# Router logits moved into the FFN, the expert blocks two stages earlier, and the last part's loads placed in the stages before it

**Profiler page.** One profiled execution on the slowest core, in us unless ns is written; L12 is line 12 of the kernel. 1 busy time (PEld: TensorE's weight loads), 2 busy tenths in 40 slices (PEclk: granted clock), 3 DMA queues, 4 the chain that ended last, 5 costly groups with the idle time before them and its releaser, 6 DMA issues.

```text
span 2006.8 us, 22074 instructions; the slowest of 8 cores (1989.0 to 2006.8 us)
## 1 busy us (share of the span) xinstructions
PE 1219.6 (61%) x5795; PEld 553.2 (28%) x5795; DVE 1337.2 (67%) x1820; ACT 649.2 (32%) x1041; POOL 485.3 (24%) x344
## 2 busy tenths in 40 slices
PE   0157755764313129688778867954237998996228
PEld 0023322322101004333333333422113443442013
DVE  5799979994599866777677667636328444457723
ACT  1233423332121212333333333334215444445530
POOL 2211212121233223233323323241170000002326
PEclk9977877877757569898889888987668999998559
DMA  9668999995578754444523232279554555443578
GB/s 182 160 131 192 207 209 243 215 201 134 135 140 146 139 104 66 95 106 100 136 78 83 74 106 62 61 188 268 196 208 103 131 135 132 115 143 123 162 272 285
DMA packets 325261, 299.30 MB, mean 149 GB/s; under 512 B 259580, under 2 KB 264076, under 8 KB 323796
## 3 DMA queue, kind: packets, MB, share of 16 engines
q1 hardware_dynamic: 299428, 203.48, 41.8%
q0 software_dynamic: 14480, 73.96, 16.3%
q10 hardware_dynamic: 11232, 20.45, 3.3%
HBM read 193.84 MB, written 99.09 MB: 146 GB/s over the span
## 4 chain that ended last, share of the span: by engine, by line
PE 32%; DVE 25%; issue 16%; DMA 9%; SPq 7%; POOL 4%; ACT 3%; ACTq 1%; another core or an unknown queue 1%; DVEq 1%; POOLq 0%
PE pp L1411 7%; PE pp L1353 5%; DVE ubuf L839 5%; DVE uam L824 5%; PE pp L1299 5%; PE pp L1301 4%; PE pp L1230 4%; PE pp L1443 3%; DMA xnT<-xnbf 3%; PE pp L1316 2%; DVE uam L830 2%; DVE ubig L842 2%; SPq L415 2%; DVE usc L827 2%; POOL s_b L1115 2%
## 5 line engine op out<-in xcount | busy, mean ns | idle before, releaser
L1109 POOL TENSOR_TENSOR ubig<-ubig,usc 128x1024 bf16<-128x1024 bf16 (+1 forms) x136 | 250.9, 1845 | 971.5 <-DVE ubig L842 971.5
L1299 PE MATMUL pp<-wgT,xqT 128*128 128x512 bf16 (+1 forms) x816 | 312.7, 390 | 265.3 <-DVE ubuf L819 240.5
L1301 PE MATMUL pp<-wuT,xqT 128*128 128x512 bf16 (+1 forms) x816 | 310.8, 389 | 0.0
L1353 PE MATMUL pp<-xn1T,wim 128*128 128x512 bf16 (+1 forms) x896 | 206.3, 387 | 155.1 <-ACT slg L695 74.6
L509 ACT ACTIVATE ubig<-ubuf 128x1024 bf16<-128x1024 f32 (+1 forms) x136 | 138.1, 1016 | 363.7 <-DVE ubuf L832 326.5
L1316 PE MATMUL pp<-wdT,hqT 128*128 128x512 bf16 x748 | 172.1, 384 | 56.9 <-DMA wdT<-ubig 35.8
L824 DVE TENSOR_REDUCE uam<-ubuf 128x64 f32<-128x1024 f32 (+1 forms) x136 | 158.7, 1167 | 56.7 <-DMA ubuf<-wg_nat 22.4
L1299 PEld LDWEIGHTS pp<-wgT,xqT 128*128 128x128 bf16 x816 | 85.1, 104 | 370.1 <-issue 298.6
L940 DVE SCALAR_TENSOR_TENSOR ci<-rawi,conv_i_sb,ci 128x512 f32<-128x512 f32 (+1 forms) x120 | 80.5, 671 | 138.7 <-ACT ci L662 125.8
L842 DVE SCALAR_TENSOR_TENSOR ubig<-ubig,ubuf 128x1024 bf16<-128x1024 bf16 (+1 forms) x136 | 160.0, 1176 | 15.2 <-DVE ubuf L839 1.4
L832 DVE TENSOR_TENSOR ubuf<-ubuf,uam 128x1024 f32<-128x1024 f32 (+1 forms) x136 | 160.0, 1177 | 14.5 <-DVE uam L830 0.5
(11 more groups left out here) (183 smaller groups left out, 1825.6 us busy)
## 6 DMA issues: line engine op xcount, KB each, us to landing
ys_d<-ysh ACTq DMA_DIRECT2D x78, 256.0 KB, 3.4
xbuf<-xin SPq DMA_DIRECT2D x34, 512.0 KB, 5.4
weE_d<-WeE POOLq DMA_DIRECT2D x32, 512.0 KB, 6.4
wec<-weE_d POOLq DMA_DIRECT2D x8, 1536.0 KB
ubuf<-wg_nat SPq DMA_DIRECT2D x22, 512.0 KB, 4.0
ubuf<-wu_nat SPq DMA_DIRECT2D x22, 512.0 KB, 5.9
xs_d<-wq_sb SPq DMA_DIRECT2D x13, 768.0 KB, 5.6
s_scr<-s_t SPq DMA_DIRECT2D x17, 512.0 KB, 3.6
```

Of the source, the lines that this page charges most:

```text
L1109: e.tensor_tensor(out=out, in0=out, in1=each16(usc[r], nb), op=ALU.mult).then_inc(sm("u_full"), 1)
L1299: e.matmul(pp[2 * (s % 3)][:, 0:n], lhs, wgT[:, IFF * k + o:IFF * k + o + n], start=(k == 0), stop=(k == KC - 1))
L1301: ins = e.matmul(pp[2 * (s % 3) + 1][:, 0:n], lhs, wuT[:, IFF * k + o:IFF * k + o + n], start=(k == 0), stop=(k == KC - 1))
L1353: ins = e.matmul(pp[bank][:, 0:gn], wim[q % 4][:, 128 * c:128 * (c + 1)], xn1T[:, TP * c + go:TP * c + go + gn], start=(c == 0), stop=(c = ...
```

**Timings so far.**

| what | us |
|---|---|
| time, median of 3 (lowest, highest) | 2005.77 (2004.86, 2009.86) |
| the profiled execution's own time, its span on the slowest core | 2008.38, 2006.8 |
| spans of the 8 cores | 1989.0 to 2006.8 |
| busy: TensorE, VectorE, ScalarE, GpSimd | 1219.6, 1337.2, 649.2, 485.3 |

**Reference program.**

```python
# layer 0
xn = layernorm(x)
s = attn0(xn)                                    # low-rank attention, token by token
g = silu(fp4_linear(silu(fp4_linear(xn, Wgate)) * fp4_linear(xn, Wup), Wdown))
x = x + s * g
# layer 1
xn = layernorm(x)
i, f, g = (xn @ W for W in (Wi, Wf, Wg))         # i, f: causal convolution of 4 taps
h[t] = sigmoid(f)[t] * h[t-1] + (silu(i) * (1 - sigmoid(f)))[t]
s = (h * rms(h) * w * silu(g)) @ Wo
z = softmax(xn @ WgE + bg)                       # 8 experts, the best 2 for each token
g = silu(sum over the two: gate_e * (xn @ We[e] + be[e]))
out = x + s * g
```

**Patch.** The router logits of a tile are computed inside the FFN from a transposed copy `zT` of its `xn1` rows (one more transposing DMA for each tile); the last five tiles follow after the FFN. The masks and places are computed in stages -1 and 0 in place of 2 and 3. The sorted rows are scattered out of two of the weight buffers (3 and 4), each loaded with 8 tiles by GpSimd's queue (before: by SyncE's queue, in 8 DMAs); six of the eight weight buffers are loaded in full ahead of the scatter, three of them while the FFN's last two tiles finish, and the two others after it. The expert blocks run in stages 9 to 28. `wo1` and the first five parts of `oT` are loaded in stage 29, the next two in stages 31 and 36, the last one after stage 39. The gathers have four buffers in place of three, and the combining is spread over stages 30 to 39 (14 tiles; before: 12 in stages 34 to 39).

```diff
-    S0 = 11
+    S0 = 9
-    S1 = 34
+    S1 = 30
     def combos_at(s):
-        return [T for T in (2 * (s - S1), 2 * (s - S1) + 1) if 0 <= T < NTM]
+        return [T for T in range(NTM) if S1 + 3 * T // 4 == s]
...
# sp_program
+        def z_load(t):
+            e.wait_ge(sm("xn1_st"), 16 * (t + 1))
+            wt(e, "z_mm", t - 1)
+            e.dma_start_transpose(blocks(zT[:, :]), blocks(xn1_d[128 * t:128 * (t + 1), :])).then_inc(sm("zT_tx"), 16)
...
+            if kind == "H" and b == 1 and a >= 5:
+                z_load(a - 4)
...
         for t in range(9, 13):
             xn1_load(t)
+        z_load(NT - 2)
         x1_store(NT - 1)
+        z_load(NT - 1)
         for t in range(13, NT):
             xn1_load(t)
-        for c in range(KC):
-            e.dma_start(out=wec[c][:, 6 * D:8 * D].rearrange("p (t d) -> p t d", d=D),
-                        in_=xn1_d[WARM + 256 * c:WARM + 256 * (c + 1), :].rearrange("(t p) d -> p t d", p=128)).then_inc(
-                sm("xrow_ld"), 16)
...
         for s in range(-3, NG):
             o_store(s - 1)
...
+            if s == S1 - 1:
+                e.wait_ge(sm("e_mm"), 2 * NBLK)
+                e.wait_ge(sm("wo_c"), 16 * 4)
+                e.dma_start(out=wo1_sb[:], in_=wo1_d[:]).then_inc(sm("wo1_ld"), 16)
+                for c in range(5):
+                    oT_load(c)
+            if s in (31, 36):
+                oT_load((s - 1) // 5 - 1)
         o_store(NG - 1)
+        oT_load(KC - 1)
...
# act_program (the FFN's tiles; the last five tiles' logits in stage -1)
+                if b == 0 and a >= 6:
+                    z_out(a - 6, 1, pp[4][:, 256:256 + NEXP])
...
# dve_program, pe_program
-            if s == 2:
+            if s == -1:
                 route_masks()
-            if s == 3:
+            if s == 0:
                 route_places()
...
# pool_program
+        x1_out(NT - 3)
+        e.wait_ge(sm("we_c"), 16 * 4 * NEXP)
+        e.wait_ge(sm("gu_mm"), 6 * NT)
+        for c in range(3):
+            wec_load(c)
+        for t in range(NT - 2, NT):
             x1_out(t)
...
+        xrow_load(0)
+        wec_load(5)
+        e.wait_ge(sm("x1_st0"), 16 * ((NT + 1) // 2))
...
+        xrow_load(1)
+        e.wait_ge(sm("z_mm"), NTM)
+        for c in range(6, KC):
+            wec_load(c)
...
         for T in range(NTM):
             for dst in (idx1, idx2):
...
-                                     in_=wec[T // 2][:, 6 * D + D * (T % 2):6 * D + D * (T % 2 + 1)],
-                                     in_offset=None).then_inc(sm("scat"), 16)
+                                     in_=wec[3 + T // 8][:, D * (T % 8):D * (T % 8 + 1)],
+                                     in_offset=None).then_inc(sm("scat%d" % (T // 8)), 16)
...
+        for i in range(2):
+            e.wait_ge(sm("scat%d" % i), 16 * 16)
+            wec_load(3 + i)
         e.wait_ge(sm("ys_st0"), 16 * NBLK)
         e.wait_ge(sm("ys_st1"), 16 * NBLK)
# pe_program
         for t in range(NT):
             for j in range(3):
+                if j == 1 and t >= 6:
+                    e.wait_ge(sm("z_full"), t - 5)
                 gate_up(t, 2 * j)
                 gate_up(t, 2 * j + 1)
+                if j == 0 and t >= 6:
+                    e.wait_ge(sm("h_silu"), 6 * t)
+                    z_mm(t - 5, pp[4][:, 256:256 + NEXP])
                 if t >= 2:
                     down(t - 2, j)
```

More of the change, by code:

```diff
@@ L128, in build_program @@
     rmsv = alloc("all", "rmsv", (128, NTM))
+    z_sb = alloc("all", "z_sb", (128, NEXP * NTM))
     R = 3
@@ L141, in build_program @@
     usc = [alloc("AB", "usc%d" % i, (128, D // 16)) for i in range(R)]
+    sel = alloc("A", "sel", (65, 3 * 128), BF16)
+    bias3 = alloc("A", "bias3", (65, D), BF16)
     wq_sb = alloc("A", "wq_sb", (128, KC * D), BF16)
@@ L173, in build_program @@
     xb1 = alloc("B", "xb1", (128, D), BF16)
+    zT = alloc("B", "zT", (128, D), BF16)
     free_group("B")
@@ L178, in build_program @@
     xn1T = alloc("D", "xn1T", (128, KC * TP), BF16)
+    wec = [alloc("D", "wec%d" % c, (128, NEXP * D), BF16) for c in range(3)]
     wim = [alloc("D", "wim%d" % i, (128, D), BF16) for i in range(4)]
@@ L213, in build_program @@
     ohm = alloc("D", "ohm", (128, NEXP * 128), BF16)
-    wec = [alloc("D", "wec%d" % c, (128, NEXP * D), BF16) for c in range(KC)]
+    wec += [alloc("D", "wec%d" % c, (128, NEXP * D), BF16) for c in range(3, KC)]
     free_group("D")
-    oT = alloc("F", "oT", (128, KC * TP), BF16)
-    gap1 = alloc("F", "gap1", (128, 4 * D), BF16)
+    x1r = [alloc("F", "x1r%d" % i, (128, D)) for i in range(4)]
+    gap1 = alloc("F", "gap1", (128, KC * TP - 8 * D), BF16)
     wo1_sb = alloc("F", "wo1_sb", (128, KC * D), BF16)
-    gap2 = alloc("F", "gap2", (128, 64 + 1536 + 1024 + 144 + 3 * D + 2 * D + 2 * D), BF16)
+    oT = alloc("F", "oT", (128, KC * T_MAIN), BF16)
+    gap2 = alloc("F", "gap2", (128, 4 * D + 4160 + 4096 + 1536 + 1024 + 144 + 3 * D + 4 * D), BF16)
     mo = alloc("F", "mo", (128, NTM * D))
-    ga = [alloc("F", "ga%d" % i, (128, D)) for i in range(3)]
-    gb = [alloc("F", "gb%d" % i, (128, D)) for i in range(3)]
-    x1r = [alloc("F", "x1r%d" % i, (128, D)) for i in range(3)]
+    gb = [alloc("F", "gb%d" % i, (128, D)) for i in range(4)]
     HB = [(0, 1024), (1024, 1024), (2048, 768)]
@@ L279, in build_program, with o_stored @@
     YB = [0, 4, 6]
-    S0 = 11
+    S0 = 9
     def blocks_at(s):
         return [b for b in (2 * (s - S0), 2 * (s - S0) + 1) if 0 <= b < NBLK]
-    S1 = 34
+    S1 = 30
     def combos_at(s):
-        return [T for T in (2 * (s - S1), 2 * (s - S1) + 1) if 0 <= T < NTM]
-    OST = [16 * ((4 * KC - 1 - i) // 3 + 1) for i in range(3)]
+        return [T for T in range(NTM) if S1 + 3 * T // 4 == s]
+    def o_stored(e, n):
+        for i in range(3):
+            wt(e, "o_st%d" % i, 16 * ((n - 1 - i) // 3 + 1))
     CASTS = [("wifg", i) for i in range(KC)] + [("we", i) for i in range(4 * NEXP)] + [("wo", i) for i in range(4)]
@@ L426, in xs_load @@
             if b == 0:
-                e.wait_ge(sm("scat"), 32 * 16)
+                e.wait_ge(sm("scat0"), 16 * 16)
+                e.wait_ge(sm("scat1"), 16 * 16)
             if b >= 3:
@@ L449, in sp_program @@
             xn1_load(t)
+        z_load(NT - 4)
         x1_store(NT - 3)
@@ L453, in sp_program @@
             xn1_load(t)
+        z_load(NT - 3)
         x1_store(NT - 2)
@@ L460, in sp_program, with oT_load @@
         e.wait_ge(sm("mwarm_ld"), 16)
[L461 to L465 removed]
+        def oT_load(c):
+            o_stored(e, 4 * (c + 1))
+            e.dma_start(out=oT[:, T_MAIN * c:T_MAIN * (c + 1)], in_=o_d[128 * c:128 * (c + 1), :]).then_inc(sm("oT_ld"), 16)
         for s in range(-3, NG):
@@ L474, in sp_program @@
                     wim_load(q)
-            if nb[1:]:
-                xs_load(nb[1])
+            for b in nb:
+                xs_load(b)
+            if s == S1 - 1:
[6 more added lines that the diff above has]
+                oT_load((s - 1) // 5 - 1)
         o_store(NG - 1)
+        oT_load(KC - 1)
         e.wait_ge(sm("i_mm"), NG)
@@ L480, in sp_program @@
         e.wait_ge(sm("g_mm"), 4 * KC)
[L481 to L489, removed]
-        for T in range(NTM):
[L491 to L498, removed]
+        for T in range(NTM):
+            if T >= 4:
+                e.wait_ge(sm("y_full"), T - 3)
+            e.dma_start(out=x1r[T % 4][:], in_=x1_scr[WARM + 128 * T:WARM + 128 * (T + 1), :]).then_inc(
+                sm("xd_ld%d" % (T % 4)), 16)
+            if T >= 4:
+                e.dma_start(out=yout[128 * (T - 4):128 * (T - 3), :],
+                            in_=mo[:, D * (T - 4):D * (T - 3)]).then_inc(sm("y_st"), 16)
+        for T in range(NTM - 4, NTM):
             e.wait_ge(sm("y_full"), T + 1)
@@ L588, in act_program, with z_out @@
         s_out(NT - 1)
+        def z_out(T, n, src):
+            e.wait_ge(sm("z_mm"), T + n)
+            e.activation(out=z_sb[:, :].rearrange("p (c t) -> p t c", t=NTM)[:, T:T + n, :],
+                         in_=src.rearrange("p (t c) -> p t c", c=NEXP), func=AF.Copy).then_inc(sm("z_full"), 1)
         def unit_src(i):
@@ L718, in g_scale @@
         def g_scale(T):
-            e.wait_ge(sm("ga_ld%d" % (T % 3)), 16 * (T // 3 + 1))
-            e.activation(out=ga[T % 3][:], in_=ga[T % 3][:], func=AF.Identity,
-                         scale=al1[:, T:T + 1]).then_inc(sm("ga_sc"), 1)
+            at_ = mo[:, D * T:D * (T + 1)]
+            e.wait_ge(sm("gab_ld%d" % (T % 4)), 32 * (T // 4 + 1))
+            e.activation(out=at_, in_=at_, func=AF.Identity, scale=al1[:, T:T + 1]).then_inc(sm("ga_sc"), 1)
         def m_silu(T):
@@ L731, in act_program @@
             h_square(s)
+            if s == -1:
+                z_out(NTM - 5, 5, pp[3][:, 256:256 + 5 * NEXP])
             for b, n in ev[0:1]:
@@ L761, in act_program @@
         last = combos_at(NG - 1)[-1]
+        prev = combos_at(NG - 2)[-1]
```

(82 more changed lines are left out.)

15 lines of the change are left out of this document (2 added, 13 removed).

**Forecast.** Layer 1 was taken as stages limited by VectorE's conv and scan or TensorE, so only waits could be won: 2006 - 26 - 25 + 4 + 3 + 8 + 2, given as 1968, set to 1966 us, range 1940 to 1988.

**Effect.** New time over old: 1.0207, so slower.

The changed kernel took 2057.23 us (median of 4 runs, 2042.46 to 2097.57), against 2007.82 us before on the same chip. The ratio is 1.0207, with a 95% interval of 1.0152 to 1.0261: slower by 2.1%, clear of noise, though the interval doesn't settle whether by more than 2%. (In some executions the cores of one die ran longer at a lower granted clock, as in the one of 2097.57 us, and the ratios leave these out where the medians and ranges don't.) The profiled execution took 2042.46 us, with spans of 2015.5 to 2040.9 us.

A forecast was written before the change was run, and what follows sets the result against it.

The forecast's parts named there:

- the early weight loads: End of the FFN: weights loaded before it ends compete with the FFN's last stores, costing 3 us.
- The wait before the last projection: After the last stage: TensorE's 37.5 us standstill for wo1 and oT shrinks to 11 us, about 26 us won.
- The added transposes in the FFN: In the FFN: the extra transposes for the logits cost 2 us.
- The single zT buffer: End of the FFN: the last tiles' logits pass through one zT buffer, holding back the last stores, 4 us.
- The start of layer 1: Most of TensorE's 28.0 us wait for projection weights behind the row loads in SyncE's queue goes, 25 us won.
- the first expert block at 1495 us: In layer 1: the block, at 1541.6 us before, starts near 1495, two stages sooner and with the wait gone.
- The 31.9 us in which TensorE waited for nothing named while the scatter ran: Start of layer 1: "issue" wait in single matmuls while the scatter fills the DMA engines; unchanged, as the bytes stay the same.
- The loads of stage 29: 4.5 MB of loads queued as the gathers start, with ScalarE needing the first gathers one stage later, cost 8 us.
- The way to the other side: zT holds 11 FFN tiles some 3 us each, stage 29 loads stall 25 us more: 2013 us; slower given 0.07.

**Why the forecast of a gain was wrong.**

Forecast were 1966 us, 2% less than before, and 0.88 for faster. It came out 2.1% slower (ratio 1.0207, interval 1.0152 to 1.0261). The forecast's sum has an error of its own: 2006 - 26 - 25 + 4 + 3 + 8 + 2 is 1972, not 1968, which doesn't change the outcome.

**The main cause.** Two parts of the change each put a wait ahead of work that was ready. The first is the logits inside the FFN, together with expert weights loaded before the FFN ends. They start layer 1 50.5 us later on the median core: 21.6 us in the 17 tiles (807.2 us for 785.6) and 28.9 us between the last gate matmul and the first layer-1 projection (73.4 us for 44.5). The routing in earlier stages, which this was to pay for, gives back most of that and not all: the first expert block comes 9.6 us later, although two stages fewer stand before it. The second is the combining from stage 30 on, next to 4.5 MB of loads issued in stage 29: from the last expert block to the last matmul of layer 1 it takes 133.2 us in place of 95.0, with a stop of TensorE of 22.6 us on core 1. With the combining alone put back to stages 34 to 39 this was 109.8 us, the kernel's ratio to before fell to 1.0057 (1.0018 to 1.0096), and the median core ended 15.2 us sooner. With the logits and the early weight loads put back too it ended another 12.5 us sooner, and the kernel was level with the one before (ratio 1.0006, interval 0.9974 to 1.0038). What was left of the change then won 24.7 us of waiting at the end and lost 28.0 us in layer 1 (572.3 us for 544.3). So even without the two losses there was no gain: the 25 us forecast at the start of layer 1 never came.

**The wait before the last projection, forecast as 26 us won: right.** `wo1` and most of `oT` are there when the scan ends, and the wait fell from 38.0 to 9.4 us. The projection kept its 57 us.

**The added transposes in the FFN, forecast as 2 us: the step that failed first.** The DMAs were costed, and they are indeed free for the tiles: with the 16 loads into `zT` issued and nobody reading them the tiles took 784.8 us. What was left out is that the few matmuls of the logits stand in TensorE's program ahead of the next gate matmuls, and wait there for `zT`, while ScalarE's copy of the result stands ahead of the next steps of the tile. In the last tile this one wait was 9.0 us on core 1, and the tile took about 12 us more. The Trainium skill says in "PSUM — Partial Sum Buffer", section "Engine vs sequencer instructions", that matmuls start and complete in program order, and that ScalarE's queue is strictly first in, first out. The trace agrees: nine waiting matmuls held TensorE for 29.70 us at the end of the FFN, while the down projection behind them stood ready for some 27 of these.

**The single zT buffer, forecast as 4 us, and the early weight loads, forecast as 3 us: mis-sized by a factor of four together.** The gap grew by 28.9 us. They were taken as two small terms that add, and they make each other worse. The transposes for `xn1T` stand ahead of the one for `zT` in SyncE's queue; beside 6 MB of weight loads (three eighths of the weights, where the forecast counted a quarter) five of them took 29.55 us to issue, and without those loads 8.82 us. With only the weights held back the gap was 54.5 us, with only the logits put back 53.7 us, with both 44.5 us: each alone costs 9 to 10 us, both together 28.9. Holding the weights back moves much of the waiting instead of ending it: TensorE's waits for `zT` after the last gate matmul fell only from 63.4 to 56.3 us, since the later ones grew. The Trainium skill's page "DMA: Bandwidth & Descriptors", section "Issuing engines are not separate DMA queues", says that DMAs from all issuing engines interleave on the same 16 DMA engines. The trace agrees: the three loads came from GpSimd's queue and the slowed transposes from SyncE's.

**The start of layer 1, forecast as 25 us won and the first expert block at 1495 us: wrong.** The wait of 28.0 us for projection weights did vanish. Waits for `zT` of 4.67 and 29.87 us came inside the same stages, after a start 54 us later on core 1, and the first block began at 1546.3 us (1541.6 before). The forecast took the block's start as set by the stage alone. That holds for core 1 of the kernel before, whose trace it read. On five of its eight cores the first block stood 12.8 to 21.5 us waiting for the last weight loads, which GpSimd issues after the scatter; an earlier stage wins nothing there. With the logits, the early weight loads and the combining all put back, six cores waited so for 15.7 to 35.7 us, and the block came 183.5 us after the start of layer 1 for 12 stages, against 179.7 us for 14 before. The scatter had not moved forward either: in the changed kernel it began at 1464.25 us on core 1, and at 1447.03 us before.

**The 31.9 us in which TensorE waited for nothing named while the scatter ran, forecast as unchanged.** It was read as pauses between single matmuls; one of the pauses alone, of 16.6 us, stands before a full group of 24. From 1450 to 1560 us in the changed kernel such waits add up to 18.2 us on core 1. With the logits, the early weight loads and the combining all put back core 5 had 48.4 us of them, 15.7 us being the wait for the last weight loads. What sets the rest is open.

**The loads of stage 29, forecast as 8 us: the right collision, and too small.** TensorE's stop was 22.6 us on core 1 (15.4 to 22.6 over the cores). The loads delayed the last stores of expert rows, and those the first gather: it was issued 15.6 us after the stores, and with the loads moved to stage 33 5.0 us after them, when the stop was 7.3 us and the stretch after the last block 122.1 us. The further 12 us down to the 109.8 us with the combining in stages 34 to 39 go to its spread over more stages, which the forecast left out; this is a difference of two runs. A wait for `oT` 4.2 us longer took back part of the win.

**The way to the other side** that the forecast named, to 2013 us, was a hold of 3 us in eleven tiles by the single buffer and its DMAs, and a stall of 25 us by the loads of stage 29. The stall was near the truth. The tiles did lose 21.6 us, through the order of the matmuls and not through the DMAs, and about half of it in the last one. The gap before layer 1 was not in it, and its chance of 0.07 was too low.

What stays open: what the kernel would gain with the last five tiles' logits alone moved back, as no run separates them from the first eleven's; why the expert blocks take 10 us more; and what their earlier stages would be worth with the scatter's chain shortened.

**What to carry to other kernels.**

A small task put into a full program can cost the wait for its slowest input, not its busy time: ask of each added instruction which ready work stands behind it on its engine, above all in the last iteration, where the slack of the steady state is gone. When loads are moved earlier, look up which short transfers of the critical chain run in that stretch, and on which queue they stand. Ask what a stage index really sets: if a chain of data arrives later than the stage, an earlier stage buys nothing. And look at all cores before pricing a wait: the one whose trace is printed may be the one that doesn't have it.

**What was not expected of the hardware.**

Transposing DMAs suffered far more from company than expected: five `xn1T` transposes of 256 KB each took 8.82 us to issue with the bulk loads held back, and 29.55 us beside three loads of 2 MB. A gather that waits for a store shows how far a store of 256 KB can be delayed: the first gather was issued 15.6 us after the last stores of expert rows beside 4.5 MB of loads, and 5.0 us after them without these.
